# A binary residual block on eight cores: x added by accumulating DMAs and TensorE in the second phase

## The chip, the cores and the metric

One Trainium2 chip, all eight cores. Each core runs the same program on its own data; there is no traffic between cores. The metric is the device time of one execution, in microseconds, of the slowest core, as the median of several runs. One execution was also recorded by the hardware profiler, and all rows below come from that record (core 0, the slowest).

## The reference

x has 32 images of 256 channels and 28 x 28 pixels, fp32. Two layers follow each other, each of this form:

```python
a1 = binary_activation(x, alpha_a1, beta_a1)      # signs, scaled
out = batchnorm(conv3x3(a1, binarize_weight(w1)), g1, b1)
out = out + x
out = maxout(out, pos1, neg1)                     # p*relu(v) - n*relu(-v)
x1 = out                                          # the second layer's input
# second layer: the same with w2, g2, ... and "out + x1"
```

The statistics of a batchnorm go over all images, so nothing of a layer's output can be finished before all images of the layer are convolved.

## The kernel before

Channels are split in two halves of 128, one channel per partition: o = 0 is called the lower half, o = 1 the upper. Every core computes the whole first layer (all 256 output channels), and of the second layer only its own 32 channels (OWN), the first 32 of its lower half. Four images make a quad (QUAD), so that 4 x 32 own channels fill 128 partitions.

First phase (0 to 253 us): x is loaded, its signs go to q, PE convolves them (L487), and the sums stay in SBUF as 16-bit integers (conv). Then the first batchnorm's coefficients are made.

Second phase (271 to 412 us, the part that is changed): a loop over images m, written out on every engine, with no planner. Each engine follows its own queue in order, and semaphores join them. For image m:

- PE fills a product bank of each half. `finish_spread(m, o)` (L505) adds a correction from box sums (L453). For the upper half `finish_input(m)` (L493) first puts x into the same bank, as an fp32 product with the identity (L502). There is one bank for each half, so image m + 1 can be filled only after DVE has read image m.
- DVE's `normalize(m, o)` (L914) scales conv, adds the bank and writes the value to `late` (L921), which has V_SLOTS = 4 slots.
- For the lower half POOL's `add_input(m)` (L1137) adds x (L1141). For one image in four, those with m mod 4 = 1 (`upper_by_pool`, L221), POOL also adds the upper half (L1145) and PE doesn't.
- ACT's `signs2(m)` (L667) takes two signs of each half (L684, L686), normally the upper half first.
- DVE's `larger_sign(m)` (L926) joins the two signs into the second layer's input (L927). It stands at the head of DVE's turn for image m + 3.
- SP loads the halves of x (`load_half`, L321) into three slots of xs, and copies the 32 own rows of the lower value to x1 (L357), which DVE's `own_branch` (L929) and `own_maxout` (L935) turn into the second layer's residual, once per quad.

Between these steps stands the second layer, a quad at a time and START = 6 images behind: its products on PE (`products2`, L530), channel sums (L440), box sums on POOL in three parts (`box_sums`, L1114), and on DVE a copy of the sums (L948), of the products (L942) and their statistics (L967). "Step" is (m - START) mod 4; each of these has its step.

Third phase (after 412 us): the last quads, the second batchnorm's coefficients and the output.

Of the kernel before, what the change touches and what calls it, by code (L numbers as in the profile page):

```python
# [40 lines left out]

PARTS = 3
Q_SLOTS, X_SLOTS, V_SLOTS = 10, 3, 4

START = 6

# [5 lines left out]
SCALE_ORDER = [0, 1, 2, 3, 5, 4, 7, 6]  # L52

LAG = 3

W1_PARTS = 3

# [13 lines left out]
def binary_resnet_block(nc, x, w1, w2, params, ident16, rows16, const32, out):  # L71
# [5 lines left out]
    with ctx:  # L77
# [3 lines left out]
        def sem(name):  # L81
            return ctx.enter_context(nc.semaphore(name))
# [87 lines left out]
        def x1(g):  # L170
            return conv[:, QUAD * g + 1, :, :].rearrange("p o f -> p (o f)").bitcast(fp32)
# [46 lines left out]

            return prod[:, 1, 0, :] if g else term[:, 0, :]

        def upper_by_pool(m):  # L221

            return (m - START) % QUAD == QUAD - 1

        def chan_quad(n):

# [10 lines left out]
        tap_split = sem("tap_split")  # L237
        taps_taken = sem("taps_taken")
        x_loaded = [sem(f"x_loaded{s}") for s in range(X_SLOTS)]
        half_loaded = [[sem(f"half_loaded{o}{s}") for s in range(X_SLOTS)] for o in range(HALVES)]  # L240
        zeroed = sem("zeroed")
        cleared = sem("cleared")
        small_step = sem("small_step")
# [28 lines left out]
        squared = sem("squared")  # L272
        fin_term = sem("fin_term")
        fin_used = sem("fin_used")
        x_added = sem("x_added")
        upper_added = sem("upper_added")
        own_moved = [sem(f"own_moved{j}") for j in range(QUAD)]
        signs_done = sem("signs_done")
        q2_ready = sem("q2_ready")
        q2_used = sem("q2_used")  # L280
# [32 lines left out]
        @block.sync  # L313
        def _(sp):
            part = FAN // W1_PARTS

            def load_x(n):
                sp.dma_start(xs[:, n % X_SLOTS, :, :].rearrange("p o f -> p (o f)"), x[n]).then_inc(
                    x_loaded[n % X_SLOTS], 16)

            def load_half(m, o):  # L321

                sp.dma_start(xs[:, m % X_SLOTS, o, :], x[m, :, o * PIX:(o + 1) * PIX]).then_inc(
                    half_loaded[o][m % X_SLOTS], 16)

            for o in range(HALVES):
                for c in range(W1_PARTS):
                    sp.dma_start(wraw[:, o, c * part:(c + 1) * part],
                                 w1[o * 128:(o + 1) * 128, c * part:(c + 1) * part]).then_inc(w1_loaded[o][c], 16)
            for k in range(X_SLOTS):  # L330
                load_x(k)
            sp.dma_start(w2raw, w2).then_inc(w2_loaded, 16)
            sp.dma_start(masks[:, :, :].rearrange("p a b -> p (a b)"), rows16[:, 128:].bitcast(fp16)).then_inc(masks_loaded, 16)
            for k in range(X_SLOTS, IMAGES):

                sp.wait_ge(q_ready, k - X_SLOTS + 1)
                load_x(k)
            sp.wait_ge(q_ready, IMAGES)
            for m in range(X_SLOTS):
                for o in (1, 0):  # L340
                    load_half(m, o)
            for m in range(IMAGES):
                g, j = m // QUAD, m % QUAD

                for o in (0, 1) if upper_by_pool(m) else (1, 0):
                    if o == 0:
                        sp.wait_ge(x_added, m + 1)
                    elif upper_by_pool(m):
                        sp.wait_ge(upper_added, m // QUAD + 1)
                    else:  # L350
                        sp.wait_ge(fin_term, 2 * m + 2)
                    if m + X_SLOTS < IMAGES:
                        load_half(m + X_SLOTS, o)


                sp.wait_ge(fin_used, 2 * (QUAD * g + 1) + 2)
                sp.dma_start(x1(g)[OWN * j:OWN * j + OWN, :], late[0:OWN, m % V_SLOTS, 0, :]).then_inc(own_moved[j], 16)  # L357
            for k, g in enumerate(LAST_ORDER):
                sp.wait_ge(out_ready, k + 1)
                sp.dma_start(out[g], x1(g)).then_inc(out_stored, 16)  # L360
            sp.wait_ge(out_stored, 16 * QUADS)

        @block.tensor
        def _(pe):
# [84 lines left out]
            def spread(bank, n, o, start=True):  # L449

                for r in range(2):
                    part = slice(64 * r, 64 * r + 64)
                    last = nc.tensor.matmul(bank[:, r, 0:TILE], place[part, n % QUAD, o, :], box[part, n // QUAD, :],  # L453
                                            start=start, stop=True)
                return last
# [37 lines left out]
            def finish_input(m):  # L493

                if m:
                    pe.wait_ge(fin_used, 2 * m)
                else:

                    pe.wait_ge(stat_used, 2 * IMAGES - 1)
                pe.wait_ge(half_loaded[1][m % X_SLOTS], 16 * (m // X_SLOTS + 1))  # L500
                for r in range(2):
                    nc.tensor.matmul(prod[:, 1, r, 0:TILE], ident32, xs[:, m % X_SLOTS, 1, TILE * r:TILE * r + TILE],  # L502
                                     start=True, stop=False)

            def finish_spread(m, o):  # L505
                if m == 0 and o == 0:
                    pe.wait_ge(place_ready, 3)
                if m == 1 and o == 0:
                    pe.wait_ge(place_ready, 4)
                if m:  # L510

                    pe.wait_ge(fin_used, 2 * m + o - 1)
                add = o == 1 and not upper_by_pool(m)
                if add and m:
                    finish_input(m)
                spread(prod[:, o, :, :], m, o, start=not add).then_inc(fin_term, 1)

            def products2(g, units):

# [91 lines left out]
        def _(act):  # L611
# [55 lines left out]
            def signs2(m):  # L667

                slot = m % V_SLOTS
                if m == 0:  # L670
                    act.wait_ge(maxout_ready, 1)
                    act.wait_ge(group_done, GROUPS * IMAGES)
                if m >= Q_SLOTS:
                    act.wait_ge(q2_used, (m - Q_SLOTS) // QUAD + 1)
                if m >= 2:
                    act.wait_ge(q2_ready, m - 1)
                for o in (0, 1) if upper_by_pool(m) else (1, 0):
                    if o == 0:
                        act.wait_ge(x_added, m + 1)
                    elif upper_by_pool(m):  # L680
                        act.wait_ge(upper_added, m // QUAD + 1)
                    else:
                        act.wait_ge(fin_used, 2 * m + 2)
                    nc.scalar.activation(inner(m)[:, o, :, :], late[:, slot, o, :].rearrange(rc, c=SIDE), ACT.Sign,  # L684
                                         bias=bias_sign[:, o:o + 1], scale=scale_pos[:, o:o + 1])
                    last = nc.scalar.activation(other_sign[:, m % 2, o * PIX:(o + 1) * PIX], late[:, slot, o, :],  # L686
                                                ACT.Sign, bias=bias_sign[:, o:o + 1], scale=scale_neg[:, o:o + 1])
                last.then_inc(signs_done, 1)

# [87 lines left out]
        def _(dve):  # L777
# [136 lines left out]
            def normalize(m, o):  # L914
                slot = m % V_SLOTS
                dve.wait_ge(fin_term, 2 * m + o + 1)
                if m >= V_SLOTS and o == 0:
                    old = m - V_SLOTS
                    dve.wait_ge(signs_done, old + 1)
                    dve.wait_ge(own_moved[old % QUAD], 16 * (old // QUAD + 1))  # L920
                stt(late[:, slot, o, :].rearrange("p (r c) -> p r c", r=2),  # L921
                    conv[:, m, o, :].rearrange("p (r c) -> p r c", r=2), scale[:, o:o + 1], prod[:, o, :, 0:TILE],
                    ALU.mult, ALU.add).then_inc(fin_used, 1)

# [4 lines left out]

            def own_branch(g):  # L930
                for j in range(QUAD):
                    dve.wait_ge(own_moved[j], 16 * (g + 1))
                ts(spare(g, 0), x1(g), 0.0, own_bend, ALU.max, ALU.mult).then_inc(straight_ready, 1)

            def own_maxout(g):  # L935
# [107 lines left out]
            dve.wait_ge(cleared, 2)  # L1043

            dve.wait_ge(rows_ready, 2)
            rows(fboxval, ftapval, D_of[1], early=True)
            for m in range(IMAGES + 3 * QUAD):
                g, step = (m - START) // QUAD, (m - START) % QUAD
# [39 lines left out]
        def _(pool):  # L1088
# [46 lines left out]
                    pool.wait_ge(box_ready, k + 1)  # L1135

            def add_input(m):  # L1137
                slot = m % V_SLOTS
                pool.wait_ge(half_loaded[0][m % X_SLOTS], 16 * (m // X_SLOTS + 1))
                pool.wait_ge(fin_used, 2 * m + 1)  # L1140
                tt(late[:, slot, 0, :], late[:, slot, 0, :], xs[:, m % X_SLOTS, 0, :], ALU.add).then_inc(x_added, 1)  # L1141
                if upper_by_pool(m):
                    pool.wait_ge(half_loaded[1][m % X_SLOTS], 16 * (m // X_SLOTS + 1))
                    pool.wait_ge(fin_used, 2 * m + 2)
                    tt(late[:, slot, 1, :], late[:, slot, 1, :], xs[:, m % X_SLOTS, 1, :], ALU.add).then_inc(upper_added, 1)  # L1145

            for s in range(Q_SLOTS):
                nc.gpsimd.memset(q[:, s, :].bitcast(fp32), 0.0).then_inc(zeroed, 1)
# [92 lines left out]
```

## Time and profile before

| What | Value |
|---|---|
| median of 3 runs | 459.88 us (459.83 to 460.11) |
| span of the profiled execution, slowest core | 458.1 us (cores 455.2 to 458.1) |
| first phase up to the last products | about 253 us |
| second phase, first to last normalisation | 271.2 to 412.9 us |
| DVE busy over the span | 416.5 us (91%) |
| PE / ACT / POOL busy over the span | 78% / 74% / 41% |

The runs lie 1.8 us above the profiled span: the span goes from the first to the last instruction, and launch and completion lie around it. A busy engine is one with an instruction under way, also one that is held up while it runs. Times in the rows are from the start of the span.

### The profile page before, as it was taken

How to read it: one execution, taken by the hardware profiler on the slowest of the kernel's cores; microseconds unless marked ns; L12 is line 12 of the kernel's file. 1: busy time of each engine (PE TensorE's matmuls, PEld its weight loads, DVE VectorE, ACT ScalarE, POOL GpSimd, SP SyncE). 2: the span in 40 equal slices, each digit the busy share in tenths (PEclk: the TensorE clock that was granted, in tenths of full speed). 3: DMA queues.
4: the chain of work that ended last, by engine and by line, in shares of the span. 5: the costliest groups of instructions: out<-in, count | busy, mean ns of one | idle time of the engine just before them, and what ended most of it. 6: DMA issues, size and time to landing. Idle time of an engine off the chain costs nothing.

```text
span 458.1 us, 7847 instructions; the slowest of 8 cores (455.2 to 458.1 us)
## 1 busy us (share of the span) xinstructions
PE 359.4 (78%) x3001; PEld 177.6 (39%) x3001; DVE 416.5 (91%) x626; ACT 340.1 (74%) x428; POOL 188.8 (41%) x161
## 2 busy tenths in 40 slices
PE   0199699999999999999999448696988867877500
PEld 0155355555555554555555213242433323333200
DVE  4579999989899898998989976998999999999797
ACT  1998778888788788888856639897977979766270
POOL 7003005340130402104040025789977979787090
PEclk9999899999999999999999856898989999998955
DMA  7967232333433433431240018785676785820006
GB/s 203 326 201 241 75 137 76 137 102 110 142 108 105 141 103 109 142 102 40 76 137 0 0 36 223 216 228 177 193 232 166 196 199 157 236 63 10 1 35 245
DMA packets 18277, 62.19 MB, mean 136 GB/s; under 512 B 2624, under 2 KB 3008, under 8 KB 18112
## 3 DMA queue, kind: packets, MB, share of 16 engines
q1 hardware_dynamic: 17664, 61.45, 44.1%
q8 instruction: 24, 0.39, 0.4%
q10 hardware_dynamic: 576, 0.24, 0.3%
q14 instruction: 13, 0.11, 0.1%
HBM read 55.26 MB, written 3.21 MB: 128 GB/s over the span
## 4 chain that ended last, share of the span: by engine, by line
PE 47%; DVE 22%; POOL 15%; issue 7%; DMA 4%; ACT 3%; SPq 0%; DVEq 0%; POOLq 0%
PE prod L487 37%; POOL late L1141 5%; DVE late L921 3%; PE term L453 3%; DVE conv L937 3%; POOL late L1145 3%; DMA conv<-w 3%; DVE q L927 3%; PE prod L502 2%; POOL hor L1129 2%; POOL vert L1122 2%; POOL box L1133 2%; PE prod L530 2%; DVE late L876 1%; PE prod L440 1%
## 5 line engine op out<-in xcount | busy, mean ns | idle before, releaser
L487 PE MATMUL prod<-q,w1t 128*128 128x392 f16 (+3 forms) x1152 | 204.1, 330 | 0.7 <-ACT w1t L706 0.7
L487 PEld LDWEIGHTS prod<-q,w1t 128*128 128x128 f16 x1152 | 107.4, 98 | 84.4 <-issue 13.8
L1122 POOL TENSOR_TENSOR vert<-sums 128x420 f16<-128x420 f16 x15 | 18.0, 1201 | 178.8 <-ACT sums L664 178.8
L684 ACT ACTIVATE q<-late,small 128x784 f16<-128x784 f32 x64 | 66.2, 1035 | 25.9 <-DVE q L927 19.6
L1141 POOL TENSOR_TENSOR late<-late,xs 128x784 f32<-128x784 f32 x32 | 61.1, 1911 | 43.0 <-DVE late L921 41.6
L652 ACT ACTIVATE late<-prod 128x784 int16<-128x784 f32 x64 | 52.5, 822 | 27.8 <-PE prod L487 27.8
L921 DVE SCALAR_TENSOR_TENSOR late<-conv,small,prod 128x784 f32<-128x784 int16 x64 | 64.5, 1020 | 7.3 <-PE prod L453 7.1
L884 DVE TENSOR_TENSOR conv<-conv,late 128x1568 int16<-128x1568 int16 x64 | 66.6, 1041 | 0.1
L891 DVE SCALAR_TENSOR_TENSOR late<-conv,term 128x784 f32<-128x784 int16 x60 | 57.9, 965 | 9.5 <-PE term L453 7.9
L686 ACT ACTIVATE w1t<-late,small 128x784 f16<-128x784 f32 x64 | 65.8, 1028 | 0.0
L876 DVE SCALAR_TENSOR_TENSOR late<-late,prod 128x784 int16<-128x784 int16 x64 | 61.8, 965 | 3.8 <-ACT late L652 3.8
L657 ACT ACTIVATE late<-late 128x784 f32<-128x784 f32 x64 | 54.4, 851 | 3.9 <-DVE late L891 3.9
L620 ACT ACTIVATE q<-xs,small 128x1568 f16<-128x1568 f32 x32 | 54.0, 1686 | 1.0 <-DMA xs<-x 1.0
L502 PE MATMUL prod<-xs,c 128*128 128x392 f32 x96 | 45.5, 604 | 5.8 <-DVE late L921 5.3
L927 DVE TENSOR_TENSOR q<-q,w1t 128x1568 f16<-128x1568 f16 x32 | 43.7, 1366 | 0.5 <-ACT w1t L686 0.5
L530 PE MATMUL prod<-q,w2t 128*32 128x378 f16 (+3 forms) x792 | 39.9, 341 | 3.2 <-DVE conv L942 3.2
L652 ACT ACTIVATE conv<-prod 128x784 int16<-128x784 f32 x32 | 26.3, 823 | 15.2 <-PE prod L487 15.2
L453 PE MATMUL prod<-box,place 64*128 64x392 f16 x136 | 24.1, 364 | 13.6 <-DVE late L921 11.9
L876 DVE SCALAR_TENSOR_TENSOR conv<-conv,prod 128x784 int16<-128x784 int16 x32 | 30.9, 965 | 0.3 <-ACT conv L652 0.2
L502 PEld LDWEIGHTS prod<-xs,c 128*128 128x128 f32 x96 | 18.9, 219 | 22.7 <-DVE late L921 12.2
L530 PEld LDWEIGHTS prod<-q,w2t 128*32 128x32 f16 x792 | 20.1, 100 | 17.8 <-issue 6.1
L453 PE MATMUL term<-box,place 64*128 64x392 f16 x120 | 20.4, 337 | 4.0 <-DVE late L891 4.0
(162 smaller groups left out, 364.5 us busy)
## 6 DMA issues: line engine op xcount, KB each, us to landing
xs<-x SPq DMA_DIRECT2D x32, 784.0 KB, 4.9
xs<-x SPq DMA_DIRECT2D x64, 392.0 KB, 4.3
conv<-late SPq DMA_DIRECT2D x32, 98.0 KB, 3.8
out<-conv SPq DMA_DIRECT2D x8, 392.0 KB, 2.5
conv<-w SPq DMA_DIRECT2D x6, 384.0 KB, 9.2
conv<-w SPq DMA_DIRECT2D x1, 1152.0 KB, 18.1
c<-const ACTq DMA_DIRECT2D x1, 128.0 KB, 10.4
masks<-rows SPq DMA_DIRECT2D x1, 98.0 KB, 17.8
```

What stands on the lines that cost most here:

```text
L453: last = nc.tensor.matmul(bank[:, r, 0:TILE], place[part, n % QUAD, o, :], box[part, n // QUAD, :], start=start, stop=True)
L487: last = nc.tensor.matmul(prod[:, i, r, 0:TILE].rearrange(rc, c=SIDE)[:, part[0], part[1]], w1c[:, GROUP_CHUNKS * i + c, :], window(n, h, ...
L502: nc.tensor.matmul(prod[:, 1, r, 0:TILE], ident32, xs[:, m % X_SLOTS, 1, TILE * r:TILE * r + TILE], start=True, stop=False)
L530: last = nc.tensor.matmul(z2_bank(g, r)[OWN * j:OWN * j + OWN, 0:TILE].rearrange(rc, c=SIDE)[:, part[0], part[1]], w2t[:, h, tap, :], wind ...
L652: nc.scalar.activation(to.rearrange("p (r c) -> p r c", r=2), prod[:, i, :, 0:TILE], ACT.Copy, scale=1.0 / PACK).then_inc(upper_ready, 1)
L684: nc.scalar.activation(inner(m)[:, o, :, :], late[:, slot, o, :].rearrange(rc, c=SIDE), ACT.Sign, bias=bias_sign[:, o:o + 1], scale=scale_ ...
L686: last = nc.scalar.activation(other_sign[:, m % 2, o * PIX:(o + 1) * PIX], late[:, slot, o, :], ACT.Sign, bias=bias_sign[:, o:o + 1], scal ...
L876: stt(to.rearrange("p (r c) -> p r c", r=2), up.rearrange("p (r c) -> p r c", r=2), -PACK, prod[:, i, :, 0:TILE], ALU.mult, ALU.add).then_ ...
L884: tt(whole, whole, hl[:, n % 2, i - 1, :, :].rearrange("p o f -> p (o f)"), ALU.add).then_inc(ready, 1)
L891: stt(z[:, o, :].rearrange("p (r c) -> p r c", r=2), conv[:, n, o, :].rearrange("p (r c) -> p r c", r=2), 1.0, bank[:, :, 0:TILE], ALU.mul ...
L921: stt(late[:, slot, o, :].rearrange("p (r c) -> p r c", r=2), conv[:, m, o, :].rearrange("p (r c) -> p r c", r=2), scale[:, o:o + 1], prod ...
L1141: tt(late[:, slot, 0, :], late[:, slot, 0, :], xs[:, m % X_SLOTS, 0, :], ALU.add).then_inc(x_added, 1)
```

## The change

In the second phase POOL no longer computes the sum of value and x. It issues, for each image, one DMA that reads the lower half of x from HBM and adds it to the value in SBUF (`accum_op`). The upper half of x is added by PE for every image, so `upper_by_pool` and its branches go. SP loads only the upper halves. Lower values get seven slots in turn: the four of `late` and the lower halves of the three slots of xs, which nothing else uses in this phase any more. The own rows are copied two images later (OWN_LAG). The diff, cut to its core:

```diff
+LOW_SLOTS = V_SLOTS + X_SLOTS
+OWN_LAG = 2
-        def upper_by_pool(m):
-            return (m - START) % QUAD == QUAD - 1
+        def low_value(m):
+            slot = m % LOW_SLOTS
+            return late[:, slot, 0, :] if slot < V_SLOTS else xs[:, slot - V_SLOTS, 0, :]
...
+            def load_upper(m):
+                sp.dma_start(xs[:, m % X_SLOTS, 1, :], x[m, :, PIX:2 * PIX]).then_inc(upper_loaded[m % X_SLOTS], 16)
...
-            for m in range(IMAGES):
-                g, j = m // QUAD, m % QUAD
-                for o in (0, 1) if upper_by_pool(m) else (1, 0):
-                    if o == 0:
-                        sp.wait_ge(x_added, m + 1)
-                    elif upper_by_pool(m):
-                        sp.wait_ge(upper_added, m // QUAD + 1)
-                    else:
-                        sp.wait_ge(fin_term, 2 * m + 2)
-                    if m + X_SLOTS < IMAGES:
-                        load_half(m + X_SLOTS, o)
-                sp.wait_ge(fin_used, 2 * (QUAD * g + 1) + 2)
-                sp.dma_start(x1(g)[OWN * j:OWN * j + OWN, :], late[0:OWN, m % V_SLOTS, 0, :]).then_inc(own_moved[j], 16)
+                load_upper(m)
+            for k in range(IMAGES + OWN_LAG):
+                if k + X_SLOTS < IMAGES:
+                    sp.wait_ge(fin_term, 2 * k + 2)
+                    load_upper(k + X_SLOTS)
+                if k >= OWN_LAG:
+                    m = k - OWN_LAG
+                    g, j = m // QUAD, m % QUAD
+                    sp.wait_ge(lower_added[m % LOW_SLOTS], 16 * (m // LOW_SLOTS + 1))
+                    sp.wait_ge(fin_used, 2 * (QUAD * g + 1) + 2)
+                    sp.dma_start(x1(g)[OWN * j:OWN * j + OWN, :], low_value(m)[0:OWN, :]).then_inc(own_moved[m % (2 * QUAD)], 16)
...
-                add = o == 1 and not upper_by_pool(m)
-                if add and m:
+                if o == 1 and m:
                     finish_input(m)
-                spread(prod[:, o, :, :], m, o, start=not add).then_inc(fin_term, 1)
+                spread(prod[:, o, :, :], m, o, start=o == 0).then_inc(fin_term, 1)
...
-                for o in (0, 1) if upper_by_pool(m) else (1, 0):
+                for o in (1, 0):
                     if o == 0:
-                        act.wait_ge(x_added, m + 1)
-                    elif upper_by_pool(m):
-                        act.wait_ge(upper_added, m // QUAD + 1)
+                        act.wait_ge(lower_added[m % LOW_SLOTS], 16 * (m // LOW_SLOTS + 1))
...
-                    old = m - V_SLOTS
-                    dve.wait_ge(signs_done, old + 1)
-                    dve.wait_ge(own_moved[old % QUAD], 16 * (old // QUAD + 1))
+                    dve.wait_ge(signs_done, m - V_SLOTS + 1)
+                if m >= LOW_SLOTS and o == 0:
+                    old = m - LOW_SLOTS
+                    dve.wait_ge(own_moved[old % (2 * QUAD)], 16 * (old // (2 * QUAD) + 1))
...
+            dve.wait_ge(q_ready, IMAGES)
             rows(fboxval, ftapval, D_of[1], early=True)
...
             def add_input(m):
-                slot = m % V_SLOTS
-                pool.wait_ge(half_loaded[0][m % X_SLOTS], 16 * (m // X_SLOTS + 1))
                 pool.wait_ge(fin_used, 2 * m + 1)
-                tt(late[:, slot, 0, :], late[:, slot, 0, :], xs[:, m % X_SLOTS, 0, :], ALU.add).then_inc(x_added, 1)
-                if upper_by_pool(m):
-                    pool.wait_ge(half_loaded[1][m % X_SLOTS], 16 * (m // X_SLOTS + 1))
-                    pool.wait_ge(fin_used, 2 * m + 2)
-                    tt(late[:, slot, 1, :], late[:, slot, 1, :], xs[:, m % X_SLOTS, 1, :], ALU.add).then_inc(upper_added, 1)
+                pool.dma_start(low_value(m), x[m, :, 0:PIX], accum_op=ALU.add).then_inc(lower_added[m % LOW_SLOTS], 16)
```

## Rows read from the trace of the kernel before

**Rows 1.** Busy time by stretch: start:end, length, busy us (instructions) per engine, granted clock, DMA share, GB/s

```profile
316.20:335.30 19.10, 17.68 (x219) 7.58 (x217) 17.65 (x20) 14.58 (x16) 16.75 (x11) 0.96 0.76 216
...
354.40:373.60 19.20, 14.83 (x190) 6.54 (x190) 19.20 (x21) 15.30 (x16) 16.03 (x10) 1.00 0.75 194
```

**Rows 2.** Chain of waits, 335 to 375 us: start, length, what

```profile
355.53 1.85 POOL late L1141
...
366.13 1.90 POOL late L1145
...
370.03 2.22 DVE conv L937
...
374.68 1.86 POOL late L1141
```

**Rows 3.** Timeline, 353 to 371 us: start, length, engine, line, operation, out<-in, shapes

```profile
353.47 0.96 DVE L927 TENSOR_TENSOR q<-q,w1t 128x1568 f16<-128x1568 f16 x1
...
364.54 1.02 DVE L967 BATCH_NORM_STATS2 zst<-conv 128x6 f32<-128x392 f32 x2
...
367.88 1.28 DVE L933 TENSOR_SCALAR conv<-conv,small 128x784 f32<-128x784 f32 x1
...
370.03 2.68 DVE L937 SCALAR_TENSOR_TENSOR conv<-conv,prm 128x784 f32<-128x784 f32 x1
370.03 1.84 POOL L1141 TENSOR_TENSOR late<-late,xs 128x784 f32<-128x784 f32 x1
```

**Rows 4.** Groups by line, 335.3 to 411.9 us (four quads): busy us, mean ns, idle before

```profile
L684 ACT ACTIVATE q<-late,small 128x784 f16<-128x784 f32 x32 | 33.1, 1035 | 15.4 <-DVE q L927 12.8 <-issue 2.7
L686 ACT ACTIVATE w1t<-late,small 128x784 f16<-128x784 f32 x32 | 32.9, 1028 | 0.0
L1141 POOL TENSOR_TENSOR late<-late,xs 128x784 f32<-128x784 f32 x16 | 29.7, 1859 | 12.2 <-DVE late L921 11.2
L927 DVE TENSOR_TENSOR q<-q,w1t 128x1568 f16<-128x1568 f16 x16 | 22.7, 1418 | 0.0
L502 PE MATMUL prod<-xs,c 128*128 128x392 f32 x48 | 19.7, 535 | 2.2 <-DVE late L921 1.8
...
L1145 POOL TENSOR_TENSOR late<-late,xs 128x784 f32<-128x784 f32 x4 | 10.4, 2599 | 0.0
```

**Rows 5.** Timeline, late in the kernel, two operations with POOL idle beside them

```profile
421.87 1.04 DVE L937 SCALAR_TENSOR_TENSOR conv<-conv,prm 128x784 f32<-128x784 f32 x1
...
449.99 0.62 DVE L1075 TENSOR_SCALAR conv<-conv,small 128x784 f32<-128x784 f32 x1
```

**Rows 6.** DMA, 335 to 412 us: queue (packets, MB, share), issues (count, KB, landing)

```profile
q1 hardware_dynamic: 5003, 13.36, 64.3%
...
xs<-x SPq DMA_DIRECT2D x28, 392.0 KB, 4.0
conv<-late SPq DMA_DIRECT2D x16, 98.0 KB, 3.6
```

**Rows 7.** DMA queue, 434 to 458 us, the output's stores

```profile
q1 hardware_dynamic: 1152, 3.21, 34.1%
```

**Rows 8.** Timeline, start of the second phase, 275 to 293 us

```profile
275.17 2.95 PE L502 MATMUL prod<-xs,c 128*128 128x392 f32 x4 [0.48 <-DVE late L921]
275.18 1.03 ACT L684 ACTIVATE q<-late,small 128x784 f16<-128x784 f32 x1
...
290.66 1.97 DVE L927 TENSOR_TENSOR q<-q,w1t 128x1568 f16<-128x1568 f16 x1
...
292.55 1.02 DVE L921 SCALAR_TENSOR_TENSOR late<-conv,small,prod 128x784 f32<-128x784 int16 x1
```

**Rows 9.** Timeline, end of the second phase, 411 to 422 us

```profile
411.83 1.02 DVE L921 SCALAR_TENSOR_TENSOR late<-conv,small,prod 128x784 f32<-128x784 int16 x1
...
419.64 0.98 DVE L927 TENSOR_TENSOR q<-q,w1t 128x1568 f16<-128x1568 f16 x1 [0.45 <-ACT w1t L686]
420.53 1.30 DVE L933 TENSOR_SCALAR conv<-conv,small 128x784 f32<-128x784 f32 x1
```

More of the change, by code:

```diff
@@ L239, in binary_resnet_block @@
         x_loaded = [sem(f"x_loaded{s}") for s in range(X_SLOTS)]
-        half_loaded = [[sem(f"half_loaded{o}{s}") for s in range(X_SLOTS)] for o in range(HALVES)]
+        upper_loaded = [sem(f"upper_loaded{s}") for s in range(X_SLOTS)]
+        lower_added = [sem(f"lower_added{s}") for s in range(LOW_SLOTS)]
         zeroed = sem("zeroed")
@@ L274, in binary_resnet_block @@
         fin_used = sem("fin_used")
-        x_added = sem("x_added")
-        upper_added = sem("upper_added")
-        own_moved = [sem(f"own_moved{j}") for j in range(QUAD)]
+        own_moved = [sem(f"own_moved{j}") for j in range(2 * QUAD)]
         signs_done = sem("signs_done")
@@ L319, in load_x @@
                     x_loaded[n % X_SLOTS], 16)
-            def load_half(m, o):
-                sp.dma_start(xs[:, m % X_SLOTS, o, :], x[m, :, o * PIX:(o + 1) * PIX]).then_inc(
-                    half_loaded[o][m % X_SLOTS], 16)
+            def load_upper(m):
+                sp.dma_start(xs[:, m % X_SLOTS, 1, :], x[m, :, PIX:2 * PIX]).then_inc(upper_loaded[m % X_SLOTS], 16)
             for o in range(HALVES):
@@ L339, in _ @@
             for m in range(X_SLOTS):
-                for o in (1, 0):
-                    load_half(m, o)
-            for m in range(IMAGES):
-                g, j = m // QUAD, m % QUAD
-                for o in (0, 1) if upper_by_pool(m) else (1, 0):
-                    if o == 0:
-                        sp.wait_ge(x_added, m + 1)
-                    elif upper_by_pool(m):
-                        sp.wait_ge(upper_added, m // QUAD + 1)
-                    else:
-                        sp.wait_ge(fin_term, 2 * m + 2)
-                    if m + X_SLOTS < IMAGES:
-                        load_half(m + X_SLOTS, o)
-                sp.wait_ge(fin_used, 2 * (QUAD * g + 1) + 2)
-                sp.dma_start(x1(g)[OWN * j:OWN * j + OWN, :], late[0:OWN, m % V_SLOTS, 0, :]).then_inc(own_moved[j], 16)
+                load_upper(m)
[9 more added lines that the diff above has]
+                    sp.dma_start(x1(g)[OWN * j:OWN * j + OWN, :], low_value(m)[0:OWN, :]).then_inc(own_moved[m % (2 * QUAD)], 16)
             for k, g in enumerate(LAST_ORDER):
@@ L499, in finish_input @@
                     pe.wait_ge(stat_used, 2 * IMAGES - 1)
-                pe.wait_ge(half_loaded[1][m % X_SLOTS], 16 * (m // X_SLOTS + 1))
+                pe.wait_ge(upper_loaded[m % X_SLOTS], 16 * (m // X_SLOTS + 1))
                 for r in range(2):
@@ L676, in signs2 @@
                     act.wait_ge(q2_ready, m - 1)
-                for o in (0, 1) if upper_by_pool(m) else (1, 0):
+                for o in (1, 0):
                     if o == 0:
-                        act.wait_ge(x_added, m + 1)
-                    elif upper_by_pool(m):
-                        act.wait_ge(upper_added, m // QUAD + 1)
+                        act.wait_ge(lower_added[m % LOW_SLOTS], 16 * (m // LOW_SLOTS + 1))
                     else:
                         act.wait_ge(fin_used, 2 * m + 2)
-                    nc.scalar.activation(inner(m)[:, o, :, :], late[:, slot, o, :].rearrange(rc, c=SIDE), ACT.Sign,
+                    value = late[:, slot, 1, :] if o else low_value(m)
+                    nc.scalar.activation(inner(m)[:, o, :, :], value.rearrange(rc, c=SIDE), ACT.Sign,
                                          bias=bias_sign[:, o:o + 1], scale=scale_pos[:, o:o + 1])
-                    last = nc.scalar.activation(other_sign[:, m % 2, o * PIX:(o + 1) * PIX], late[:, slot, o, :],
+                    last = nc.scalar.activation(other_sign[:, m % 2, o * PIX:(o + 1) * PIX], value,
                                                 ACT.Sign, bias=bias_sign[:, o:o + 1], scale=scale_neg[:, o:o + 1])
@@ L917, in normalize @@
                 if m >= V_SLOTS and o == 0:
-                    old = m - V_SLOTS
-                    dve.wait_ge(signs_done, old + 1)
-                    dve.wait_ge(own_moved[old % QUAD], 16 * (old // QUAD + 1))
-                stt(late[:, slot, o, :].rearrange("p (r c) -> p r c", r=2),
+                    dve.wait_ge(signs_done, m - V_SLOTS + 1)
+                if m >= LOW_SLOTS and o == 0:
+                    old = m - LOW_SLOTS
+                    dve.wait_ge(own_moved[old % (2 * QUAD)], 16 * (old // (2 * QUAD) + 1))
+                to = late[:, slot, 1, :] if o else low_value(m)
+                stt(to.rearrange("p (r c) -> p r c", r=2),
                     conv[:, m, o, :].rearrange("p (r c) -> p r c", r=2), scale[:, o:o + 1], prod[:, o, :, 0:TILE],
@@ L931, in own_branch @@
                 for j in range(QUAD):
-                    dve.wait_ge(own_moved[j], 16 * (g + 1))
+                    m = QUAD * g + j
+                    dve.wait_ge(own_moved[m % (2 * QUAD)], 16 * (m // (2 * QUAD) + 1))
                 ts(spare(g, 0), x1(g), 0.0, own_bend, ALU.max, ALU.mult).then_inc(straight_ready, 1)
```

## The prediction, made before the changed kernel was built or run

> **What bounds the kernel now.** I read the busy time by stretches first. The second phase, in which each image is normalised, gets its input x added and is turned into signs, runs from 271 to 412 us; from image 6 on it repeats every four images (a quad). In one quad DVE is busy 19.20 of 19.20 us, ACT 15.30, POOL 16.03, PE 14.83 at a granted clock of 1.00 (of 2.4 GHz), the DMA engines 0.75 [rows 1]. A DVE without a gap looks like the bound, but the chain of waits says something else: most of its pieces in this stretch are POOL's, L1141 (lower add) over the box sums to L1145 (upper add), then DVE's L937, then the next quad; L1141 begins at 355.53 and again at 374.68, so a quad takes 19.15 us [rows 2]. The timeline joins the two readings: L937 starts in the same moment as a POOL add of 1.84 us and takes 2.68 us [rows 3], where the same line takes 1.04 late in the kernel with POOL idle [rows 5]. 1.84 + 0.84 = 2.68, so DVE's busy time here is partly time blocked by POOL.
>
> How much? L937 loses 2.68 - 1.04 = 1.64 per quad. L933 takes 1.28 [rows 3] against 0.62 for the same kind of operation at the end [rows 5], so 0.66. L927 has a mean of 1.418 [rows 4] and 0.96 where nothing disturbs it [rows 3]: 4 x 0.46 = 1.83. Together 4.13 us, so DVE's own work in a quad is 19.15 - 4.13 = **15.0 us**. ACT's is 15.3, from eight pairs of signs [rows 1, 4].
>
> **The change part by part.** *POOL.* Removed per quad: four lower adds of 1.86 and one upper add of 2.60 [rows 4], 10.0 us; the five box sums, 16.03 - 10.0 = 6.0 us, stay. Added: four DMA issues. No row shows a DMA issued by POOL. One costs between nothing and the add that it replaces (1.86), so POOL has 6.0 to 13.4 us. DVE's loss, scaled by POOL's busy time, is then 4.13 x 6.0 / 16.03 = 1.55 to 4.13 x 13.4 / 16.03 = 3.45, and DVE needs **16.6 to 18.5 us**. I take the low end, since an issue moves no 128 x 784 operands.
>
> The page "SBUF — State Buffer" of the Trainium skill (the box on "DVE blocks DMA", Door table) has a rule against this change: descriptors of a GpSimd DMA are written by GpSimd and starve while DVE runs in a mode that takes the shared ports. The one likely place is L933, once per quad; by that rule one accumulation in four starts up to 1.3 us later, which the slack below covers, and the sum stays.
>
> *PE.* The upper half was left to POOL for one image in four (the images with m mod 4 = 1); now PE adds all of them. L502 is 19.7 us for 12 images [rows 4], 1.64 each. PE goes from 14.83 to **16.5 us** per quad. In the steady part it lies beside DVE's 16.6.
>
> *PE and DVE together.* They hand two product banks to and fro: PE fills the upper bank of image m + 1 only after DVE emptied that of m, and DVE waits for the fill. PE's heavy step (the one with 64 second-layer products) is not DVE's heavy step (own_branch, own_maxout), so the two don't add to the larger sum alone. I add 0.9 us, an estimate, which also holds the wait on own_moved: the copy of own rows is now issued two images late (OWN_LAG), just behind PE's upper spread of image m - 1, and own_branch comes about 3.9 us of DVE work later (L921 1.02 twice and L967 about 1 [rows 3, 8], L927 0.96), while such a copy lands in 3.6 [rows 6]. Behind own_branch on DVE stands the next upper normalisation, and PE behind that. So the quad is 16.6 + 0.9 = **17.5 us**, 4.375 per image.
>
> *The new waits.* POOL's issue waits for the lower normalisation, as the add did; the box sums are queued behind it, and have 4 us of room. ACT's lower signs wait for the DMA's landing; L927 for these signs comes three images later on DVE. Round that loop lie L921 (1.02), the latency L, two signs (2.06) and L927 (0.96): 3P >= L + 4.0 with P the time per image. At 4.375 L may be 9.1 us; at today's 4.77, 10.3. A half of x loaded by SP lands in 4.0 us [rows 6]. Add 0 to 1.5 for reading the old value (below) and 0 to 1.9 for POOL's issue: 4.0 to 7.4; I take 6.5. It is hidden. Seven lower buffers leave the reuse wait (image m - 7) idle. SP now waits for the landing of image k - 2 before it can load a later upper half, which is needed three images on; with L under 9 this is hidden too. The wait for q_ready ahead of the coefficient rows asks for signs that all the products already used, and costs nothing.
>
> *The DMA engines.* In the steady stretch of 77 us the queue takes 64.3%, 49.5 us for 13.36 MB [rows 6], 270 GB/s; a half of x (0.40 MB) costs 1.49 us of all 16. Counting four halves that the last images no longer load, an image needs (49.5 + 4 x 1.49) / 16 = 3.47 us. The accumulation must also read 0.40 MB from SBUF. Nothing in the trace does that, so the bounds are: nothing (it runs beside the read from HBM), 1.0 us at the rate of the final stores, which read SBUF too (3.21 MB in 34.1% of 24 us, 392 GB/s [rows 7]), or 1.49 at the loads' own rate. An image then needs **3.5, 4.5 or 5.0 us** of DMA. I take the middle of the first two, 4.0, under the engines' 4.375, as a read of SBUF does not wait for HBM.
>
> *The steady sum.* Images 6 to 31 go from 292.55 [rows 8] to 411.83 [rows 9], 25 x 4.77 us. At 4.375 they win 25 x 0.396 = **9.9 us**.
>
> *Start.* The lower half of x can no longer be fetched ahead. ACT's first lower signs start at 275.2 today, after the add [rows 8]; now the lower normalisation of image 0, which ends near 272.2, is followed by 6.5 of DMA, so 278.7. ACT is then busy without a gap until it has caught up, and L927 of image 3, which ends at 292.6 today [rows 8], comes later by what ACT can't recover. Image 1 adds an L502, 2.95 us long there [rows 8] in place of 1.64, as PE has just been waiting and has the low clock, to the chain of upper halves. Between 0.5 and 4 us, I take **2**.
>
> *End.* The last lower normalisation starts at 411.83 and ends at 412.85. With L = 6.5 the last two signs end at 421.4 and L927 at 422.4, against 420.6; the own rows land near 422.9, where L933 now starts at 420.5 [rows 9]. **2 us** lost, between 0.5 and 4.
>
> Sum: 458.1 - 9.9 + 2 + 2 = 452.2 us of span. The median of the runs is 459.88, 1.8 above the profiled span (launch and end lie outside), so 452.2 + 1.8 = **454.0 us**.
>
> **The rivals.** *DMA becomes the bound (slower).* If the second read costs as much as the first, an image needs 4.96 us of DMA, more than today's 4.77: 25 x 0.19 = 4.8 us lost in place of 9.9 won, and with start and end 458.1 + 4.8 + 4 + 1.8 = **468.7**. It decides from 4.61 us per image on, where the steady part no longer pays for start and end. For it speaks the DMA share, 0.75 to 0.76 already [rows 1]; against it, that 392 GB/s are reached where SBUF is the source [rows 7]. The Trainium skill's page "Collectives: The Full Stack" (section on the fold count) says that an add in the DMA path needs two source reads on the same ring and runs at about half the rate of a copy; no run here shows it yet, and by it the rival's time would hold.
>
> *POOL's issue blocks DVE as the add did.* DVE stays at 18.5 us or PE and DVE interlock worse; 18.5 / 4 = 4.625 per image gives 458.1 - 3.6 + 4 + 1.8 = **460.3**; with nothing won at all, 463.9. For it: the blocked 4.13 us are a fact. Against: an issue is no read of two 128 x 784 operands.
>
> *Latency is the bound (slower).* If L is 12 us, P = 16 / 3 = 5.33: 25 x 0.56 = 14 us lost, and some 5 us more each at start and end than taken above: 458.1 + 14 + 14 + 1.8 = **488**. It decides from L = 9.8 on (4.61 x 3 - 4.0). Against it: SP's loads land in 4.0.
>
> **How the numbers follow.** Forecast (a quad of 16.6 to 18.1 us, 448 to 458): 0.54. POOL's issue (458 to 464): 0.16, half of it within the measurement's reach. DMA as the bound (464 to 471): 0.22. Latency: 0.08. A measurement of this kernel can tell about 0.2%, 0.9 us. Faster: 0.54 and a part of the second case, 0.57; same 0.08; slower 0.22 + 0.08 + 0.05 = 0.35. The range 447 to 469 leaves out the latency case, the slow tail of the DMA case and a steady part better than 16.6; the forecast's own range is 448 to 458.
>
> **What would show it.** Right: a quad of about 17.5 us, L937 near 1 us in most quads, DVE and PE both over 90% busy, ACT's lower signs not waiting in the steady part, landing of the accumulations under 9 us, the chain of waits through PE and DVE. Wrong: a DMA share over 0.95 in the quads (first rival), L937 still at 2 us or more beside POOL's issues (second), L927 waiting for ACT and ACT for the DMA with the engines below 0.9 (third).

## The result, and the profile after

The changed kernel is slower: 1.0083 times the kernel before (95% interval 1.0058 to 1.0108), 460.1 x 1.0083 = 464 us where 454.0 was forecast. Its 21 executions scatter, from 460.9 to 473.6 us (median 467.8), and the ratio leaves the disturbed ones out; the one that was profiled (469.0 us) is among those, as the cores 4 to 7 ran longer at a lower clock, so I read its slowest core, core 4 (span 467.0 us), beside cores 0 to 3 (453.6 to 459.6 us), which were not disturbed.

Lines have moved: the normalisation is L916, the larger sign L922, own_branch L929, own_maxout L933, PE's input add L497, POOL's issue L1136, the copy of own rows L352. From image 6 to image 31 the lower normalisations run from 293.56 to 418.47 us on core 4 and from 292.02 to 408.75 on core 0: 5.00 and 4.67 us per image (4.81 on core 3), against 4.77 before and 4.375 forecast. On core 4 the start (image 6 at 293.56 in place of 292.55) and the end (467.0 - 418.47 = 48.5 us, before 46.3) cost 1.0 and 2.3 us. The images cost 25 x 0.225 = 5.6, and 5.6 + 1.0 + 2.3 = 8.9 us is the whole difference of the two spans.

Two stretches of core 4, columns as in [rows 1]:

```profile
316.20:335.30 19.10, 14.18 (x150) 6.03 (x146) 12.69 (x15) 12.42 (x14) 7.03 (x9) 0.82 0.77 165
...
354.40:373.60 19.20, 17.09 (x207) 7.46 (x209) 17.29 (x20) 16.18 (x18) 8.59 (x9) 1.00 0.95 206
```

POOL has gone from 16.0 us to 7.0 and 8.6, and DVE has gaps: the old chain through POOL's adds [rows 2] is gone, and no engine is full; the DMA engines come nearest, at 0.95 in the second stretch. What DVE waits for on core 4, 271 to 412 us (total us, times, longest):

```profile
DVE conv L929 <- DMA conv<-late: 11.7, 4, 5.4
DVE late L916 <- PE prod L448: 11.6, 12, 2.6
DVE conv L929 <- DMA conv<-xs: 3.1, 2, 2.9
```

Own_branch, for which this view of the kernel before has no wait, now stands 14.8 us for the copies of own rows on core 4. It waits on every core, and where it waits longer the span is longer, nearly in order:

| Core | 0 | 1 | 2 | 3 | 4 | 5 | 6 | 7 |
|---|---|---|---|---|---|---|---|---|
| own_branch's wait, us | 7.7 | 7.5 | 9.2 | 10.9 | 14.8 | 15.6 | 14.3 | 10.8 |
| span, us | 454.3 | 453.6 | 457.7 | 459.6 | 467.0 | 463.3 | 462.6 | 461.0 |

One of these places in the timeline of core 4:

```profile
311.82 0.33 SPq L326 DMA_DIRECT2D xs<-x  x1
...
312.25 0.51 SPq L352 DMA_DIRECT2D conv<-late  x1
...
320.62 0.63 DVE L929 TENSOR_SCALAR conv<-conv,small 128x784 f32<-128x784 f32 x1 [5.43 <-DMA conv<-late]
...
322.29 2.95 PE L497 MATMUL prod<-xs,c 128*128 128x392 f32 x4 [4.92 <-DVE late L916]
```

SP issues the copy (98 KB) 0.4 us behind a load of 392 KB. The chain of waits follows it:

```profile
312.25 8.24 DMA conv<-late
320.62 0.63 DVE conv L929
321.24 0.95 DVE late L916
322.29 2.95 PE prod L497 x4
```

It lands 8.24 us later. DVE waits 5.43 us at own_branch, behind it stands the upper normalisation, and behind that PE, for 4.92 us. PE then pays once more: its input add takes 2.95 us where the same add takes 1.58 a little later; the granted clock is 0.50 during that add (322.3 to 325.3 us) and 0.82 over the stretch. The DMA table of core 4, 297 to 412 us, columns as in [rows 6]:

```profile
q0 software_dynamic: 3230, 9.03, 46.1%
q1 hardware_dynamic: 4229, 11.06, 35.4%
...
xs<-x SPq DMA_DIRECT2D x22, 392.0 KB, 5.3
late<-x POOLq DMA_DIRECT2D x14, 392.0 KB, 7.4
xs<-x POOLq DMA_DIRECT2D x9, 392.0 KB, 6.8
conv<-late SPq DMA_DIRECT2D x12, 98.0 KB, 6.0
conv<-xs SPq DMA_DIRECT2D x11, 98.0 KB, 6.2
```

The copies of own rows land in 6.0 and 6.2 us, on cores 0 to 3 in 4.8 to 5.6, against 3.6 before.

### The profile page after: what moved, and what is told of

It reads as the page before. It is cut to its first block, busy times and chain, and to the rows that moved or that the text cites. A ratio compares the mean times of both kernels' runs of the same rounds, so it can differ in the third digit from the quotient of the medians.

```text
span 467.0 us, 7887 instructions; the slowest of 8 cores (453.6 to 467.0 us)
## 1 busy us (share of the span) xinstructions
PE 373.4 (80%) x3033; PEld 183.1 (39%) x3033; DVE 401.3 (86%) x626; ACT 339.8 (73%) x428; POOL 129.9 (28%) x153
## 4 chain that ended last, share of the span: by engine, by line
PE 58%; DVE 19%; DMA 14%; ACT 5%; issue 3%; SPq 1%; DVEq 0%; ACTq 0%
PE prod L482 36%; PE prod L497 7%; DMA conv<-late 6%; PE prod L524 4%; DMA xs<-x 4%; DVE late L916 3%; PE term L448 3%; PE term L524 3%; DMA conv<-xs 2%; PE prod L448 2%; DMA late<-x 2%; DVE late L884 1%; DVE late L869 1%; PE prod L435 1%; DVE q L922 1%
## 5 line engine op out<-in xcount | busy, mean ns | idle before, releaser
L497 PE MATMUL prod<-xs,c 128*128 128x392 f32 x128 | 58.9, 589 | 22.5 <-DVE late L916 22.5
L677 ACT ACTIVATE q<-late,small 128x784 f16<-128x784 f32 x52 | 53.7, 1032 | 25.8 <-DMA late<-x 18.8
L1119 POOL TENSOR_TENSOR vert<-sums 128x420 f16<-128x420 f16 x15 | 15.9, 1063 | 177.6 <-ACT sums L658 177.6
L916 DVE SCALAR_TENSOR_TENSOR late<-conv,small,prod 128x784 f32<-128x784 int16 x52 | 52.9, 1024 | 12.0 <-PE prod L448 11.6
L679 ACT ACTIVATE w1t<-late,small 128x784 f16<-128x784 f32 x52 | 53.4, 1027 | 0.0
L922 DVE TENSOR_TENSOR q<-q,w1t 128x1568 f16<-128x1568 f16 x32 | 43.2, 1350 | 4.8 <-ACT w1t L679 4.8
L497 PEld LDWEIGHTS prod<-xs,c 128*128 128x128 f32 x128 | 24.7, 214 | 44.9 <-DVE late L916 29.5
L1136 POOL DMA_DIRECT2D late<-x x20 | 17.7, 885 | 69.6 <-DVE late L916 69.6
```

The source lines that it names most:

```text
L677: nc.scalar.activation(inner(m)[:, o, :, :], value.rearrange(rc, c=SIDE), ACT.Sign, bias=bias_sign[:, o:o + 1], scale=scale_pos[:, o:o + 1])
L916: stt(to.rearrange("p (r c) -> p r c", r=2), conv[:, m, o, :].rearrange("p (r c) -> p r c", r=2), scale[:, o:o + 1], prod[:, o, :, 0:TILE] ...
```

## The experiments

Theory A: the slow thing is the wait for the copies of own rows. Theory B: the accumulations load the 16 DMA engines, and that sets the pace whoever waits. All ratios are to the kernel before on the same chip.

**Own_branch two images later** (theory A's wait taken away, all DMAs kept).

```diff
-                if step == 0 and 0 <= g < QUADS:
+                if step == 2 and 0 <= g < QUADS:
                     own_branch(g)
...
-                if step == 0 and 0 <= g < QUADS:
+                if step == 2 and 0 <= g < QUADS:
                     own_maxout(g)
```

> The changed kernel with one edit: DVE's own_branch and own_maxout of a quad stand two images later (step 2 in place of step 0). Theory A (the own rows' copy is the new wait: it lands 5 to 8 us after its issue in place of 3.6, and own_branch stops DVE, 14.8 us in total on the slowest core of the changed kernel, 7.7 on the best): DVE's wait for the copy is gone, quads go to 17 to 18 us on every core, about 452 to 456 us. Theory B (the 16 DMA engines are full, 0.90 to 0.98 in the quads, and set the pace whoever waits): the wait moves to ACT's lower signs or to PE's upper add, no more than 2 us are won against the changed kernel, 461 or more.

452.1 us, ratio 0.9805 (0.9772 to 0.9838). The wait for the copies is gone on all eight cores, and the spans of one execution lie 5.0 to 7.9 us apart, in the changed kernel 9 to 22. Images come every 4.34 us (293.01 to 401.49, core 4). What is left in the view of waits:

```profile
ACT q L677 <- DMA late<-x: 11.1, 8, 3.4
DVE q L922 <- ACT w1t L679: 8.5, 10, 1.6
...
ACT q L677 <- DMA xs<-x: 4.1, 4, 2.2
```

Theory A holds for some 12 us (464 to 452). ACT still waits for accumulations, and DVE for ACT, with a DMA share of 0.91 to 0.98 in the quads.

**The copy issued first; the copy issued one image earlier.** Two other ways to the same wait, with DVE's order left alone.

```diff
             for k in range(IMAGES + OWN_LAG):
-                if k + X_SLOTS < IMAGES:
-                    sp.wait_ge(fin_term, 2 * k + 2)
-                    load_upper(k + X_SLOTS)
                 if k >= OWN_LAG:
...                                              # wait for the accumulation, copy own rows
+                if k + X_SLOTS < IMAGES:
+                    sp.wait_ge(fin_term, 2 * k + 2)
+                    load_upper(k + X_SLOTS)
```

> The changed kernel with SP's two steps of a turn exchanged: the copy of own rows of image k - 2 is issued as soon as the accumulation has landed, ahead of the wait for PE's upper sum and of the 392 KB load. Theory A with the order as the cause: the copy lands in about 4 us and starts some us earlier, DVE's wait at own_branch under 3 us in total, 453 to 458. Theory B: landing stays at 5 us or more, and the time within 2 us of the changed kernel.

456.0 us, 0.9898 (0.9862 to 0.9934). The copies land in 4.9 to 5.1 us, not the 4 expected, but start earlier; 0 to 2.8 us of waiting are left on a core.

```diff
-OWN_LAG = 2
+OWN_LAG = 1
```

> The changed kernel with OWN_LAG = 1: the copy of own rows is issued one image earlier (some 4 us), if the accumulation has landed by then, with 6.4 to 7.4 us of landing; SP waits for it ahead of its next load. If own_branch's wait for the copy is what made the changed kernel slow, most of the gain of moving own_branch appears here too, 452 to 457. If SP, held up by that wait, loads the upper halves late, PE waits for them and it is 458 or more.

455.6 us, 0.9886 (0.9831 to 0.9941); on its slowest core one wait of 2.0 us is left, on no core more than 2.4 in all. Three edits that have only this wait in common win 8 to 12 us each.

**The accumulation left out.**

```diff
-                pool.dma_start(low_value(m), x[m, :, 0:PIX], accum_op=ALU.add)
+                pool.dma_start(low_value(m), x[m, :, 0:PIX])
```

> The changed kernel with the accumulation left out: the same DMAs from POOL overwrite the value with the lower half of x, so no old value is read (and the normalised lower half is lost). Theory B: a DMA of POOL then costs the engines about 1.4 us like a load by SP, in place of 2.5; DMA share in the quads 0.65 to 0.75, landing 4 to 5 us, quads about 17 us, 450 to 455 us. Theory A alone (order of the copies, not the engines' load): the copy of own rows still stands behind a 392 KB load, lands in 5 us or more, and half of the loss stays, 457 to 461.

453.4 us, 0.9845 (0.9814 to 0.9875), 3.6 us under theory A's 457 to 461 and inside theory B's window. In this version the normalised lower half is lost. The DMA share falls to 0.56 to 0.77 in the quads. Own_branch still waits 10.2 us on core 4 (6.1 to 10.2 on the eight cores): the copies land in 4.6 to 4.9 us even now, and the two that DVE waits for longest, issued at 291.60 and 311.99, in 6.2 and 5.9, in stretches with a DMA share of 0.56 to 0.71. They stand 0.4 us behind a load of 392 KB in SP's queue, as in the changed kernel. So the wait does not need full engines. The price of an accumulation follows from POOL's queue, 297 to 395 us, here:

```profile
q0 software_dynamic: 1705, 8.59, 29.3%
```

and with own_branch late, accumulating:

```profile
q0 software_dynamic: 3272, 9.15, 58.1%
q1 hardware_dynamic: 4286, 11.17, 34.7%
```

58.1% of 98 us for 9.15 MB is 2.50 us per half of x (0.401 MB); the plain write costs 28.7 / 8.59 x 0.401 = 1.34, SP's loads 1.22. Reading the old value thus costs 1.2 us. The Trainium skill's page "Collectives: The Full Stack" (section on the fold count) has the ring collective that adds, ReduceScatter, at about half the rate of the one that copies, as the add reads two sources. Here it is 2.50 against 1.34, which agrees.

**Both suspects away** (own_branch late, plain writes; the two diffs above together).

> The changed kernel with own_branch two images later and the accumulation left out (POOL's DMAs overwrite the value; the normalised lower half is lost). It takes away both suspects. Theory A and B each hold a part: with own_branch late the changed kernel took 452.1, with plain writes 453.4. If the engines' load still binds once the wait is gone (DMA share 0.91 to 0.99 there), this gives 447 to 450. If PE and DVE bind by then (both 17 to 18 us of 19.1), it stays at 451 to 453.

442.3 us, 0.9589 (0.9550 to 0.9627), below every window that I had given. What the late own_branch won (12 us) and what the plain writes won (10.5) add up (464 - 442 = 22): two causes, not one, as the plain writes by themselves had left most of the wait. The stretches:

```profile
316.20:335.30 19.10, 19.10 (x234) 8.57 (x237) 19.10 (x25) 18.69 (x21) 9.89 (x13) 1.00 0.74 230
...
373.60:392.70 19.10, 19.10 (x229) 8.49 (x228) 19.10 (x24) 18.73 (x21) 7.80 (x10) 1.00 0.68 204
```

In these two PE and DVE are full together, ACT nearly. An image takes 3.96 to 4.02 us, 15.9 to 16.1 per quad.

**Accumulations kept, SP's loads cut** to a quarter (PE then adds old data), with own_branch late.

```diff
-                sp.dma_start(xs[:, m % X_SLOTS, 1, :], x[m, :, PIX:2 * PIX])
+                sp.dma_start(xs[:, m % X_SLOTS, 1, 0:PIX // 4], x[m, :, PIX:PIX + PIX // 4])
```

> The changed kernel with own_branch at step 2, the accumulations kept as they are, and SP's loads of the upper half cut to a quarter of their columns (PE then adds three quarters of old data). That takes about 0.9 us of DMA per image from the engines (three quarters of 1.2) and nothing from the accumulation itself. If what still binds at 452.1 is the load on the 16 DMA engines as a whole, the quads go towards those of the version with plain writes: DMA share below 0.9, 443 to 448 us. If it is the accumulation's own length from issue to landing (6.9 to 7.4), that length stays above 6 and the time at 450 to 453.

447.7 us, 0.9741 (0.9711 to 0.9771), with a DMA share of 0.73 to 0.82, and the accumulations, unchanged themselves, land sooner:

```profile
late<-x POOLq DMA_DIRECT2D x14, 392.0 KB, 5.6
xs<-x POOLq DMA_DIRECT2D x9, 392.0 KB, 5.3
xs<-x SPq DMA_DIRECT2D x22, 98.0 KB, 3.2
conv<-late SPq DMA_DIRECT2D x13, 98.0 KB, 3.1
```

So less load shortens every transfer, and it is worth 4.4 of the 9.8 us between 452.1 and 442.3 by the medians, 2.9 by the ratios (0.9805 - 0.9741). The other 5 to 7 us are not settled: DVE is full here (19.10 of 19.10 us) and its L922 takes 1.225 us against 1.070 with plain writes, whose issue keeps POOL 0.55 us in place of 0.88; that this shifts the box sums onto L922 fits, but no run isolates it.

**The other part alone**: the kernel before, PE adding every upper half, POOL every lower one.

```diff
-            return (m - START) % QUAD == QUAD - 1
+            return False
```

> The kernel before with one part of the change alone: PE adds the upper half for every image; POOL still adds every lower half. If POOL's adds were the bound (chain of waits of before), one add of 2.6 us less per quad gives a quad of about 17.5 us, 449 to 452 us. If PE's extra 1.6 us per quad and its single bank bind, the time stays at 459 to 462. It prices the PE part of the change by itself.

452.4 us, 0.9824 (0.9803 to 0.9845). A quad is 17.50 us: L1141 starts at 353.78 and at 371.28, as in [rows 2] where it took 19.15. Half of the change, without one accumulating DMA, does as well as the whole with its wait mended.

**Two controls**: own_branch late in the kernel before, and in the version just shown.

> A control: the kernel before with the same move of own_branch and own_maxout to step 2. There DVE never waits for the copy of own rows. Theory A says the move works by that wait alone: 459 to 461, no change. If it wins by another order of DVE's work beside POOL's adds (L937 no longer begins with an add), 453 to 457, and part of what the move won in the changed kernel is not the wait.

458.6 us, 0.9936 (0.9908 to 0.9965). DVE's new order alone is worth 0.64%, some 3 us, beside POOL's adds; up to that much of the 12 may be order and not wait. The two edits of SP alone, which keep DVE's order, won 8 and 8.4.

> The kernel before with PE adding every upper half and with own_branch and own_maxout at step 2, POOL adding every lower half: the accumulating DMAs taken out of the best version so far. If the accumulation is worth something once the wait is gone, this is slower than 452.1 (453 to 457); if it is worth nothing, 449 to 453.

457.8 us, 0.9923 (0.9894 to 0.9951), slower than the same without the move by 5 us, which is above both windows: beside POOL's adds the late place is a bad one (ACT waits 20.2 us for L927; why is not shown). Against this version the accumulations win 5.6 us, against the best place of own_branch nothing.

**Both moves together** (late, copy first).

> The changed kernel with both moves: own_branch at step 2 and the copies of own rows issued ahead of SP's wait and load. With the wait gone already, theory A expects nothing more from the order, 451 to 453. If the load of the upper half, now issued a little later, binds, 453 to 456.

451.4 us, 0.9786 (0.9751 to 0.9821): the lowest of the versions that compute the whole, not apart from 452.1 or from 452.4 by their intervals.

**Fewer accumulations.** With own_branch late, SP loads the lower half of one image in four, or two, and POOL adds it.

```diff
             def add_input(m):
                 pool.wait_ge(fin_used, 2 * m + 1)
+                if pooled(m):                    # m % 4 == 2; or m % 4 in (0, 2)
+                    pool.wait_ge(low_loaded[...], ...)
+                    tt(low_value(m), low_value(m), pooled_x(m), ALU.add).then_inc(x_added, 1)
+                    return
```

> The changed kernel with own_branch at step 2, and for one image in four (m mod 4 = 2) the lower half of x is loaded by SP and added by POOL, in place of an accumulating DMA; six lower buffers. If the DMA engines bind (an accumulation costs them 2.5 us, a load 1.2 to 1.4), a quad loses 1.1 to 1.3 us of DMA and 0.5 to 1 us of its time: 446 to 450 in place of 452. If POOL's add, blocked by and blocking DVE, costs as much, 451 to 454.

> The same with two images in four (m mod 4 = 0 and 2) added by POOL; five lower buffers. DMA alone would give 443 to 449; with two adds of 1.9 us per quad beside DVE's two-operand instructions, some of it is lost again. Theory of the engines: faster than the one-in-four version. Theory of the blocked DVE: 450 to 455, slower than it.

455.4 us, 0.9899 (0.9859 to 0.9940), and 456.3, 0.9912 (0.9877 to 0.9947): both slower than 452.1 and above every window given. They have six and five lower buffers in place of seven, but DVE waits for none of them. The DMA share falls to 0.79 to 0.84, and DVE becomes full (19.10 of 19.10), with the larger sign at 1.529 and 1.646 us on average, 1.188 without POOL's adds. Relief of the engines is lost again to DVE.

## Why the prediction was wrong

**The step that failed** is the one that put the wait on own_moved, with all that PE and DVE lose on each other, into 0.9 us per quad (5.6 us over 25 images): "own_branch comes about 3.9 us of DVE work later", "while such a copy lands in 3.6". The 3.9 was about right: from the issue of the awaited copy to the moment when DVE is free it is 2.9 to 4.6 us on core 4, 3.5 to 4.6 on core 0. The 3.6 was not: the awaited copies on core 4 land in 4.7 to 8.2 us, all copies in 4.8 to 6.2 (medians of the eight cores). Out of that came waits of 7.5 to 15.6 us, and taking them away in three ways wins 8 to 12 and gives 452.1 to 456.0, around the 454.0.

The 3.6 was read from the kernel before, and in the same text I raised the DMA engines' load without raising it. The load is not the whole reason. With plain writes the copies take 4.6 to 4.9 us at a share of 0.56 to 0.77, before 0.75 to 0.76; with the copy ahead of the load, 4.9 to 5.1; with the accumulations kept and the loads cut to 98 KB, 3.1. How much is due to the accumulations and how much to the load just ahead in SP's queue, no run separates.

**A second term was mis-sized**: what a loaded DMA costs. I had 4.0 us of DMA per image. With own_branch late it is 0.928 x 4.34 = 4.03, but the agreement is luck: I had 3.47 and half of 1.0 for the old value, and it is 1.2 for the old value, so 2.8 for the rest. The 1.2 lies between the two bounds 1.0 and 1.49. And I counted zero for the load as it stayed below the time per image. At a share of 0.93 the landings swing (ACT waits of up to 3.4 us), and the load costs 3 to 10 us. The first rival was thus half right: not a bound that is reached, a load that delays.

**Latency.** I took 6.5 us; the profile's page has 7.2 and 6.8 us, under the 9.1 that the loop bears. ACT's lower signs waited 27 us in all on core 4, yet DVE waited only 2.5 us for ACT there: most of it was hidden, as forecast. Once own_branch no longer waits, DVE's waits for ACT are 8.5 us.

**What held.** POOL's issue does not block DVE as the add did (second rival): it takes 0.88 us, as the mean of L1136, and L933 takes 1.03 us in place of 2.68 [rows 3] and L929 0.63 in place of 1.28 (with own_branch late, L933 takes 1.83 again). Beside the issue L922 keeps its 0.96, beside a box sum it does not, as two pairs of the version with cut loads show:

```profile
362.94 0.96 DVE L922 TENSOR_TENSOR q<-q,w1t 128x1568 f16<-128x1568 f16 x1
...
366.27 1.59 DVE L922 TENSOR_TENSOR q<-q,w1t 128x1568 f16<-128x1568 f16 x1
```

```profile
362.82 0.90 POOL L1136 DMA_DIRECT2D late<-x  x1 [2.53 <-DVE late L916]
...
365.77 1.25 POOL L1119 TENSOR_TENSOR vert<-sums 128x420 f16<-128x420 f16 x1
367.10 1.51 POOL L1121 TENSOR_TENSOR vert<-vert,sums 128x420 f16<-128x420 f16 x1
```

The part that I left to the box sums, 1.55 us per quad, is larger: L922 alone has a mean of 1.447 on core 4, 1.9 us per quad over 0.96. The Trainium skill's page "SBUF — State Buffer" (box on "DVE blocks DMA") lets POOL's issues starve beside some DVE operations; the accumulating issues' means lie between 0.87 and 0.90 us in all runs here and the longest of core 4 takes 1.03, so these show no starved one.

PE's 16.5 us per quad is nearly the floor: 15.9 to 16.1 with both suspects away, where PE is full. The quad of 17.5 us is what the change does without the wait: 4 x 4.34 = 17.4. That is in part luck, as the 0.9 in it stood for PE and DVE and for the copy, while what DVE waits for in the quads there is ACT. Start and end, put at 2 us each, cost nothing clear on cores 0 to 3 (image 6 at 290.41 to 293.72, before 292.55; the end 45.6 to 46.5, before 46.3), 1.0 and 2.3 on core 4, and 0.5 and 3.5 on core 4 with own_branch late.

**Open**: what makes one core of the changed kernel wait longer than another (their spans differ by 9 to 22 us, and the slowest core changes from run to run; without the wait they differ less); what share of the copy's landing each cause has; and the 5 to 7 us named above.

## What to carry to other kernels

When a change puts more on the DMA engines, take no landing time of the kernel before: re-price every transfer that something waits for, the small ones first, and put their readers where twice the old landing is covered. Try the parts of a change one by one: here the small part (PE's add) had the whole gain (452.4), the large one lost it again, and even with its wait mended it adds nothing clear of noise (452.1). A share below 1 is no proof that a resource costs nothing.

## What the runs showed of the hardware that I had not expected

A copy of 98 KB inside SBUF lands in 3.1 us where the engines are busy 0.73 to 0.82 of the time with few other bytes in SP's queue, in 3.6 before, and in 6.0 at a share up to 0.95. What else moves thus sets much of its length, and the mean share does not rank it: at 0.56 to 0.77, behind loads of 392 KB, it takes 4.6 to 4.9. An accumulating DMA of 392 KB takes 2.50 us of all 16 engines, a plain write by the same queue 1.34. And a wait has an echo: after PE stood 4.92 us, its next input add ran at the lower of its two clocks (granted clock 0.50, 1.2 of 2.4 GHz) and took 2.95 us for 1.58.
